# Row quantisation numbers in a gated cross-attention kernel: the lower bound straight from minimum times reciprocal, and expert scales written where they are kept

### What does this kernel compute?

```python
def qgroup(w):                      # QMAX = 15, GS = 128
    w2 = w.reshape(-1, GS)
    wmax = jnp.max(w2, -1, keepdims=True)
    wmin = jnp.min(w2, -1, keepdims=True)
    scales = jnp.clip(wmax - wmin, 1e-05, None) / QMAX
    base = jnp.clip(jnp.round(-wmin / scales), 0.0, QMAX)
    wq = (jnp.clip(jnp.round(w2 / scales) + base, 0.0, QMAX) - base) * scales
    return wq.reshape(shp)
...
k = qgroup(k); v = qgroup(v)
...
for e in range(E):
    up = jax.nn.silu(hn @ qgroup(w1[e]).T) * (hn @ qgroup(w3[e]).T)
    moe = moe + rw[:, e:e + 1] * (up @ qgroup(w2[e]).T)
```

### What does the change do?

The lower bound `lo` was MAGIC minus the clipped rounded base, made in five operations. It is now made in three: minimum times reciprocal, plus MAGIC and at most MAGIC, at least MAGIC − 15. In `m_scales` the base is then got from `lo` by one subtraction, and scale is written into `msc`, where it was copied to before. `quant_scales` and `row_bounds` change in the same way.

```diff
 (m_scales)
-                sc_, mn, rc, bs = v["scale"], v["min"], v["recip"], v["base"]
-                for k in range(a, b):
+                sc_, mn, rc, bs = msc[:, MT * n:MT * n + MT], v["min"], v["recip"], v["base"]
+                for k in range(a, min(b, 7)):
...
-                        dve.wait_ge(s["m_step"], 7 * n + k)
+                        dve.wait_ge(s["m_step"], 6 * n + k)
...
                     elif k == 3:
-                        ins = V.scalar_tensor_tensor(bs, mn, -1.0, rc, ALU.mult, ALU.mult)
+                        ins = V.tensor_tensor(bs, mn, rc, ALU.mult)
                     elif k == 4:
-                        ins = V.tensor_scalar(bs, bs, MAGIC, None, ALU.add)
+                        ins = V.tensor_scalar(bs, bs, MAGIC, MAGIC, ALU.add, ALU.min)
                     elif k == 5:
-                        ins = V.tensor_scalar(bs, bs, MAGIC, 0.0, ALU.subtract, ALU.max)
+                        ins = V.tensor_scalar(v["lo"], bs, MAGIC - QMAX, None, ALU.max)
                     elif k == 6:
-                        ins = V.tensor_scalar(bs, bs, QMAX, -1.0, ALU.min, ALU.mult)
-                    elif k == 7:
-                        V.tensor_copy(msc[:, MT * n:MT * n + MT], sc_)
-                        ins = V.tensor_scalar(v["lo"], bs, MAGIC, None, ALU.add)
-                    ins.then_inc(s["m_stats" if k == 7 else "m_step"], 1)
+                        ins = V.tensor_scalar(bs, v["lo"], MAGIC, None, ALU.subtract)
+                    ins.then_inc(s["m_stats" if k == 6 else "m_step"], 1)
 (row_bounds; the same in quant_scales)
-                step(V.scalar_tensor_tensor(v["base"], v["min"], -1.0, v["recip"], ALU.mult, ALU.mult))
-                step(V.tensor_scalar(v["base"], v["base"], MAGIC, None, ALU.add))
-                step(V.tensor_scalar(v["base"], v["base"], MAGIC, 0.0, ALU.subtract, ALU.max))
-                step(V.tensor_scalar(v["base"], v["base"], QMAX, -1.0, ALU.min, ALU.mult))
-                step(V.tensor_scalar(v["lo"], v["base"], MAGIC, None, ALU.add))
+                step(V.tensor_tensor(v["base"], v["min"], v["recip"], ALU.mult))
+                step(V.tensor_scalar(v["base"], v["base"], MAGIC, MAGIC, ALU.add, ALU.min))
+                step(V.tensor_scalar(v["lo"], v["base"], MAGIC - QMAX, None, ALU.max))
                 step(V.tensor_scalar(v["hi"], v["lo"], QMAX, None, ALU.add))
```

### Where does the old version spend its time?

The page is one execution under the profiler, slowest core; times in us unless marked ns, Lnnn a source line. Parts: engine busy times, 40 slices in busy tenths (PEclk is TensorE's granted clock), DMA queues, the critical chain, the costliest instruction groups (busy, mean ns, idle before and its releaser), DMA issues.

```text
span 459.0 us, 8722 instructions
## 1 busy us (share of the span) xinstructions
PE 383.8 (84%) x3418; PEld 324.9 (71%) x3418; DVE 332.9 (73%) x755; ACT 202.9 (44%) x351; POOL 196.3 (43%) x198
## 2 busy tenths in 40 slices
PE   1887787889869799982878589998899899999993
PEld 1666565779737687862767468897788788878882
DVE  6479898998746574479799989964477978754335
ACT  3346575647453224250421346444634555544420
POOL 2023334243415556633254477873117443931122
PEclk9999999999979899998798779999699999999997
DMA  8501020101415224000000000004000000000001
GB/s 304 205 25 64 26 65 24 43 2 41 190 43 189 97 96 116 3 0 0 2 0 0 1 0 2 2 1 160 1 1 2 0 1 1 0 2 1 0 1 46
DMA packets 6374, 20.22 MB, mean 44 GB/s; under 512 B 952, under 2 KB 1208, under 8 KB 6080
## 3 DMA queue, kind: packets, MB, share of 16 engines
q1 hardware_dynamic: 6336, 19.70, 12.4%
HBM read 19.13 MB, written 0.56 MB: 43 GB/s over the span
## 4 chain that ended last, share of the span: by engine, by line
PE 48%; DVE 29%; POOL 10%; issue 8%; ACT 3%; DMA 1%; POOLq 0%; DVEq 0%; ACTq 0%
PE ps L1364 9%; PE ps L188 6%; PE ps L189 5%; PE ps L182 4%; PE ps L184 3%; PE ps L183 3%; PE ps L988 3%; PE ps L1187 2%; POOL stg L327 2%; PE ps L1074 2%; PE ps L1228 2%; DVE prob L1486 2%; DVE den L1492 1%; DVE mx L1484 1%; POOL hid L376 1%
## 5 line engine op out<-in xcount | busy, mean ns | idle before, releaser
L1364 PEld LDWEIGHTS ps<-q1s,hid 128*128 128x128 f32 (+1 forms) x512 | 64.7, 192 | 9.1 <-issue 4.5
L1364 PE MATMUL ps<-q1s,hid 128*128 128x128 f32 (+1 forms) x512 | 67.3, 279 | 1.3 <-DVE hid L1970 1.3
L1983 DVE SCALAR_TENSOR_TENSOR hid<-ps,msc,act 128x512 f32<-128x512 f32 x56 | 41.8, 748 | 33.9 <-PE ps L1364 31.3
L820 ACT ACTIVATE act<-ps,msc 128x512 f32<-128x512 f32 x56 | 38.3, 687 | 55.7 <-PE ps L189 54.3
L188 PE MATMUL ps<-xh,w13T 128*128 128x512 f32 x112 | 50.4, 450 | 4.3 <-DVE xl L1450 1.6
L481 POOL TENSOR_TENSOR room<-room,hid 128x512 f32<-128x512 f32 x16 | 20.8, 1302 | 65.9 <-DVE hid L1970 65.6
L189 PE MATMUL ps<-xl,w13T 128*128 128x512 f32 x112 | 45.1, 402 | 0.0
L321 POOL TENSOR_TENSOR prob<-prob,rden 128x512 f32<-128x512 f32 x24 | 24.7, 1043 | 39.7 <-DVE rden L1494 39.7
L376 POOL TENSOR_TENSOR hid<-hid,room 128x512 f32<-128x512 f32 x22 | 29.2, 1328 | 28.8 <-DVE hid L1718 16.8
L1718 DVE TENSOR_TENSOR hid<-act,ps 128x512 f32<-128x512 f32 x22 | 15.1, 684 | 25.5 <-ACT act L668 25.4
L524 ACT ACTIVATE prob<-prob 128x512 f32<-128x512 f32 x26 | 16.3, 626 | 37.8 <-DVE prob L1868 22.4
(11 more groups left out here) (265 smaller groups left out, 1052.0 us busy)
## 6 DMA issues: line engine op xcount, KB each, us to landing
room<-gates_dram SPq DMA_DIRECT2D x10, 512.0 KB, 5.3
stg<-wm_dram SPq DMA_DIRECT2D x8, 448.0 KB, 4.9
wst<-w_dram SPq DMA_DIRECT2D x8, 257.0 KB, 4.2
st<-wm_dram SPq DMA_DIRECT2D x4, 448.0 KB, 4.8
st<-wl_dram SPq DMA_DIRECT2D x1, 1280.0 KB, 8.9
room<-gu_dram SPq DMA_DIRECT2D x1, 1152.0 KB, 6.6
cT<-ctx_dram SPq DMA_DIRECT2D x2, 512.0 KB, 6.3
room<-d_dram SPq DMA_DIRECT2D x1, 704.0 KB, 7.8
```

Of the source, the lines that this page charges most:

```text
L820: nc.scalar.activation(act[:, c, :], bank(c), ACT.Silu, scale=msc[:, g:g + 1]).then_inc(s["m_act"], 1)
L1364: ins = T.matmul(ps[:, 6 + c, P * t:P * t + P], hid[r, c, P * t:P * t + P], w2T[r, m, :], start=(m == lo and t == 0), stop=(m == hi), skip ...
L1983: V.scalar_tensor_tensor(hid[:, c, :], bank(2 + c), msc[:, g:g + 1], act[:, c, :], ALU.mult, ALU.mult).then_inc(s["m_up"], 1)
```

### How fast was the old version?

| | |
|---|---|
| time, median of 3 runs | 460.68 us (460.59 to 463.01) |
| the profiled execution's own time / its span | 460.82 us / 459.0 us |
| TensorE matmul busy | 383.8 us (84%) |
| VectorE busy | 332.9 us (73%), 755 instructions |
| ScalarE busy | 202.9 us (44%) |
| GpSimd busy | 196.3 us (43%) |
| chain that ended last, by engine | TensorE 48%, VectorE 29%, GpSimd 10%, issue 8%, ScalarE 3% |

### What was predicted before the run?

A chain of small VectorE operations, releasing GpSimd and through it ScalarE, was taken as the bound. Terms of 1.6, 0.5 and 0.3 us sum to 2.4, a little given back: 458.4 us, range 456.9 to 460.2.

### Did it help?

About level: a run takes 0.48% less time than it did.

| | before | changed |
|---|---|---|
| median of 20 runs each | 462.42 us (460.26 to 465.08) | 459.9 us (457.62 to 462.39) |
| ratio, with its 95% interval | | 0.9952 (0.9931 to 0.9974) |
| the profiled execution's own time / its span | 460.82 / 459.0 us | 457.62 / 455.8 us |
| VectorE busy | 332.9 us, 755 instructions | 329.1 us, 725 instructions |

By the ratio the kernel is faster by 0.48%, which is 2.2 us (1.2 to 3.2); the two medians lie 2.5 us apart. The ratios of this document are of fast runs, which leaves out one run of 465.0 us of a kernel further down (the short bounds of rows alone). The forecast was 2.3 us less than a base of 460.68 us, the median of three runs; over 20 runs that base is 462.42 us.

What follows compares the result with a forecast made beforehand.

Steps and rivals of the forecast that it cites:

- A chunk gains 0.27, on the path at chunks 0 to 3 and probably 4 and 5: In `m_scales`, the wait from VectorE to GpSimd's multiply falls from 0.52 to 0.25 us; six chunks give 1.6 us.
- Two operations go at the bounds of the first eight groups, 0.5 us: In the inner attention's `row_bounds`, two operations of 0.21 to 0.24 us leave the path, 0.5 us.
- Weights of the attention, 24 later groups and chunks 6 to 11 together 0.3 us, for they lie beside waits on TensorE: `quant_scales`, the other 24 groups' bounds and chunks 6 to 11 lie mostly beside TensorE waits, 0.3 us together.
- The strongest way to a slower kernel is collision: Small VectorE operations beside the wrong work lose about 1 us each; five such hits on the path give 463.3 us.
- A little will be given back where ScalarE or TensorE was the next to end: Where ScalarE or TensorE was next to end, a little of the 2.4 us gain is lost again.
- The chances: For the whole kernel: faster by over 0.5% 0.48, within 0.5% 0.48, slower by over 0.5% 0.04; edge at 458.38 us.

Runs made afterwards that it cites:

- short bounds of rows alone: Kernel before with only `quant_scales` and `row_bounds` shortened, `m_scales` left as it was: ratio 0.9933 (0.9905 to 0.9960); with the clock taken out 1.3 us less.
- short chunk numbers alone: Kernel before with only `m_scales` shortened, `quant_scales` and `row_bounds` left: ratio 0.9986 (0.9961 to 1.0011); with the clock taken out 1.5 us less.

### Why the forecast of the whole came close and one of its parts failed

The main cause of the measured outcome, 2.2 us less (ratio 0.9952, 0.9931 to 0.9974), is that two fewer VectorE operations of some 0.2 us stand between a chunk's minimum and GpSimd's multiply, at the chunks of expert weights that are quantised beside the first attention and the first experts. With the short chunk numbers alone, chunks 0 to 5 each won 0.27 to 0.29 us between the same TensorE instructions, and with four operations more they lost 0.81 to 0.85 each, 0.20 to 0.21 per operation. In the changed kernel the six give 1.66 us. The rest comes from the bounds of keys, values and attention weights: 0.63 us at the first eight groups and 0.43 at the attention's weights, the latter where TensorE has its full clock there. Chunk 8 adds 0.29. These sum to 1.66 + 0.63 + 0.43 + 0.29 = 3.0 us, of which 0.1 is given back behind chunk 8. With TensorE's clock taken out of the times, the changed kernel is 2.7 us faster (± 0.4 in the fit) than 35 runs of the kernel before that were taken later, and 3.0 faster than another 23.

Point by point:

- **"A chunk gains 0.27, on the path at chunks 0 to 3 and probably 4 and 5": right, for chunk 4 too.** It was read from the chain of waits before: 0.52 us from the start of the last but two operations to GpSimd's start, of which 0.25 remain. The trace after shows 32.72 to 32.97, which is 0.25. Chunk 4's stretch went from 14.07 to 13.79 us, chunk 5's from 8.02 to 7.72. That the chain named the operations as releasers was enough: each engine was idle until the one before it ended, and nothing else was close behind.
- **"Two operations go at the bounds of the first eight groups, 0.5 us": near in size, 0.63 measured, but by another way.** The price of the two operations that go isn't what was won. One VectorE operation of this list is caught by an addition on GpSimd that starts at its own time, and it is the fifth of the list in both kernels; what counts is the work left behind it. Before, that was the upper bound (0.37 us from the collision's end to the first clip) and four clips; now it is three clips, and one clip less is some 0.3. That this comes near the price of two operations of 0.21 to 0.24 is luck.
- **"Weights of the attention, 24 later groups and chunks 6 to 11 together 0.3 us, for they lie beside waits on TensorE": this step failed.** No row was given for this term. The numbers of the attention's weights alone are worth 0.43 us, and chunk 8 is worth 0.29, 0.7 us in place of 0.3 for all three; at the 24 later groups four operations more cost 0.45 us (± 0.5), which isn't clear of zero. The error was to read slack from one execution. In that trace of the kernel before, ScalarE started the rounding of the attention's weights 1.4 us after their numbers were done (105.33 to 106.72), so they seemed free. But TensorE had a granted clock of 0.84 in that stretch, with part of it at 1.2 GHz; it held ScalarE and, through ScalarE, GpSimd back, so GpSimd's subtraction of the context started at 105.46, just behind the last number. In the traces with full clock there (changed kernel: 1.00) the subtraction started at 104.74, beside the numbers; a copy of 8 numbers took 2.35 us, and ScalarE waited 1.67 us for the end of the numbers. At full clock the stretch took 10.36 us with the old numbers of the attention's weights and 9.93 with the short ones, and with four operations more at this place it grew by 0.83 us.
- **"The strongest way to a slower kernel is collision": the collisions came, and cost nothing more.** At the first eight groups the microsecond went from one operation to another; at the attention's weights the old numbers meet it as well (2.36 us with the short chunk numbers alone), only not in the one trace that was read. Where GpSimd starts its long operation at its own time, removing small operations in front of it changes which one is caught, not how long, and moves work from behind the collision to the front of it. The Trainium skill's "SBUF — State Buffer", section "Who interferes with whom", has GpSimd share one port pair with those VectorE operations that use it (copies and tensor_scalar in the modes that take two ports, and operations with two inputs in SBUF); whichever issues first has it for its whole instruction. The trace agrees (a tensor_scalar of 8 numbers started 0.10 us behind an addition on GpSimd and ended 0.03 us behind it).
- **"A little will be given back where ScalarE or TensorE was the next to end": found, and as small as said.** Behind chunk 8 the stretch from 400 to 404 us takes 4.09 us in place of 3.98 (4.07 with the short chunk numbers alone, 3.99 with the short bounds of rows alone); which engine ended it wasn't followed, and in the other stretches at the same clock nothing clear is given back. What moves single executions is the clock: one trace of the changed kernel had TensorE at half clock right behind chunk 0, and the step took 12.04 us in place of 10.99. Over the runs the time rises by 0.23 us for each microsecond at half clock. The changed kernel's mean clock was 0.938, that of the kernel before 0.941 in other runs; whether the change moves it isn't settled.
- **The time and the chances.** The base, 460.68 us, came from three runs; 20 runs spread from 460.3 to 465.1 and their median is 462.42. The forecast 458.4 us was therefore 1.5 us under the median of 459.9, while the gain of 2.3 us agreed with the ratio's 2.2 to 0.1 us. So close an agreement is luck: the interval is 1.2 to 3.2 us, and at equal clock the gain is 2.7 to 3.0, mostly because the term for the attention's weights and the late chunks was too small. The ratio times the base of 20 runs, 460.2, stands at the upper end of the range (456.9 to 460.2). The chances gave as much to "within 0.5%" as to "faster": a gain of 0.48% lies on that edge, but it is clear of zero, and the forecast should have said so.

### What carries over to other kernels?

A chain of tiny dependent VectorE operations costs about 0.2 us each here, with 7, 8 or 20 numbers per partition alike; where the chain of waits passes from VectorE to another idle engine, the two removed at each of six chunks came back whole. Where one of them meets a long operation of GpSimd, count instead what is left behind the meeting. The Trainium skill's "VectorE: DVE Perf Modes", section "Rules for kernel authors", says to minimise the operation count, and the 0.205 us per operation here agrees. Before slack is read from one trace, look at the granted clock of that stretch: slack beside a slow TensorE may not be there in the next execution. And for effects of half a per cent compare stretches between the same instructions at the same clock; 12 runs alone put the chunks' 1.5 us at 0.65 and the rows' 1.3 us at 3.1.

### What did the runs show of the hardware that was not expected?

- How much of an execution TensorE spends at half clock changes from run to run of one kernel, and where it does changes from trace to trace (behind chunk 0, from 36.9 to 47 us, four of the eight traces have 3.4 us of it and four none): 20 runs of the changed kernel had mean clocks of 0.931 to 0.945; the fastest (457.62 us) had 0.945, and the five at 0.931 took 461.9 to 462.4 us.
- Small VectorE operations that met a two-input operation of GpSimd over a whole tile lasted until that one ended: a copy of 8 numbers took 2.35 us beside a 2.35 us subtraction, and 0.17 us without it. GpSimd's own time didn't change (2.36 us without the collision). It isn't so for every operation: a reciprocal of 8 numbers took its usual 0.20 us beside the same kind of addition that held `q_lo` (at 271.32 us in the trace before), and a clip took 0.34 us beside a GpSimd operation of 4 numbers (at 112.29) and 1.32 us beside that addition (at 234.29).
